# A feed-forward part scheduled batch by batch, with the router's steps between halves of its layers, and the affine step of its norm on ScalarE

**Profile.** One profiled execution on the slowest core, in us unless ns is written; L12 is line 12 of the kernel. 1 busy time (PEld: TensorE's weight loads), 2 busy tenths in 40 slices (PEclk: granted clock), 3 DMA queues, 4 the chain that ended last, 5 costly groups with the idle time before them and its releaser, 6 DMA issues. The chain is left out here.

```text
span 608.4 us, 12219 instructions
## 1 busy us (share of the span) xinstructions
PE 502.8 (83%) x3527; PEld 351.0 (58%) x3528; DVE 385.5 (63%) x1296; ACT 235.1 (39%) x480; POOL 317.6 (52%) x368
## 2 busy tenths in 40 slices
PE   2998999989999957877997389899989636969990
PEld 1444554545545426777997144544656626959990
DVE  3787978887788745761447639741684677423454
ACT  1232676767666833331444043201032222423440
POOL 1347258944256575375456585057241475784552
PEclk9998999999989978996999599999989956998996
DMA  7167122224322113353445100000000012332253
GB/s 198 33 180 230 41 61 95 80 76 133 92 58 75 46 41 101 103 130 96 110 123 156 41 0 0 1 1 1 0 1 0 23 48 69 95 89 62 70 155 117
DMA packets 46520, 46.11 MB, mean 76 GB/s; under 512 B 8661, under 2 KB 39952, under 8 KB 46320
## 3 DMA queue, kind: packets, MB, share of 16 engines
q1 hardware_dynamic: 36384, 30.70, 18.9%
q0 software_dynamic: 4544, 9.35, 4.6%
q10 hardware_dynamic: 5536, 5.38, 2.9%
HBM read 31.68 MB, written 15.12 MB: 77 GB/s over the span
## 5 line engine op out<-in xcount | busy, mean ns | idle before, releaser
L1265 ACT ACTIVATE store<-ps 128x512 f32<-128x512 f32 x160 | 90.5, 596 | 42.2 <-PE ps L817 41.8
L1037 DVE TENSOR_REDUCE at_mx<-ps 128x1 f32<-128x512 f32 (+1 forms) x128 | 73.3, 615 | 15.8 <-PE ps L804 15.4
L475 POOL DMA_INDIRECT expert_rows<-r_rows,r_sloti x64 | 62.5, 976 | 30.6 <-issue 16.3
L802 PE MATMUL ps<-at_hats 72*128 72x512 bf16 (+3 forms) x256 | 68.9, 307 | 5.7 <-DVE at_mx L1037 4.0
L1351 POOL TENSOR_SCALAR_AFFINE_SELECT store<-store 128x512 f32<-128x512 f32 x64 | 38.9, 636 | 47.0 <-ACT store L1265 46.9
L817 PE MATMUL ps<-at_hats 74*128 74x512 bf16 (+3 forms) x256 | 60.8, 301 | 1.5 <-DMA at_hats<-at_mT 1.2
L611 POOL DMA_INDIRECT expert_results<-at_vall x39 | 39.3, 1008 | 38.8 <-DVE at_vall L553 24.3
L611 POOL DMA_INDIRECT expert_results<-store x39 | 38.9, 997 | 34.6 <-DVE store L553 23.4
L834 PE MATMUL ps<-store,at_vext 128*32 128x128 f32 (+3 forms) x512 | 49.3, 463 | 5.6 <-POOL store L1351 5.6
L804 PE MATMUL ps<-c_mask_q_bf,c_ident_bf 128*128 128x128 bf16 x256 | 50.3, 222 | 0.0
L585 PE MATMUL ps<-at_vall,at_hats 128*128 128x128 f32 x312 | 44.8, 290 | 3.1 <-issue 1.5
(11 more groups left out here) (310 smaller groups left out, 1027.6 us busy)
## 6 DMA issues: line engine op xcount, KB each, us to landing
at_hats<-parts SPq DMA_DIRECT2D x48, 96.0 KB
at_hats<-parts SPq DMA_DIRECT2D x16, 288.0 KB
moe_w<-moe_w_dram SPq DMA_DIRECT2D x8, 512.0 KB, 4.4
store<-ssm_tables_dram SPq DMA_DIRECT2D x35, 86.0 KB
at_vall<-expert_rows SPq DMA_DIRECT2D x39, 64.5 KB
store<-expert_rows SPq DMA_DIRECT2D x39, 64.5 KB
at_hats<-expert_results SPq DMA_DIRECT2D x8, 256.0 KB, 3.5
sm_gates<-expert_results SPq DMA_DIRECT2D x8, 256.0 KB, 3.5
```

The costliest lines, as they stand in the source:

```text
L475: pool.indirect_dma_start(self.xs_dram[:, :], bass.IndirectOffsetOnAxis(self.sloti[:, n, k:k + 1], 0), self.rows[:, k, n, :], None).then_i ...
L802: pe.matmul(bankA(n)[:, col:col + (t + 1) * P], hatq[0:MROW, slot, h, t * P:(t + 1) * P], hatk[0:MROW, slot, h, 0:(t + 1) * P], start=True ...
L1037: m = dve.tensor_reduce(mx[:, u % 2, t, h:h + 1], bankA(n)[:, 0:(t + 1) * P], AX.X, ALU.max)
L1265: act.activation(pt[:, u % 2, j // 2, S * (j % 2):S * (j % 2 + 1)], bankB(n), ACT.Exp).then_inc(s_e, 1)
```

**Timings so far.**

| | before |
|---|---|
| median of 3 runs | 610.2 us |
| the profiled execution, its time | 610.13 us |
| the profiled execution, its span | 608.4 us |
| PE busy | 502.8 us (83%) |
| DVE busy | 385.5 us (63%) |
| POOL busy | 317.6 us (52%) |
| ACT busy | 235.1 us (39%) |
| mean granted TensorE clock | 0.926 |

**Computes.**

```python
    # third part, its end
    y_gated = (y_proj * gate_values + concept_preserved) / 2.0
    x2 = residual + y_gated
    xn2 = _ln(x2, norm2_g, norm2_b)
    h = jax.nn.gelu(xn2 @ W1.T + b1, approximate=False)     # 128 -> 512
    return x2 + h @ W2.T + b2                               # 512 -> 128
...
# fourth part, on _layernorm(x): 8 experts, each token goes to 2
    logits = jnp.einsum('btd,ed->bte', x, Wr)
    probs = jax.nn.softmax(logits / TEMPERATURE, axis=-1)
    topk_vals, topk_idx = jax.lax.top_k(probs, TOPK)
    router_weights = topk_vals / topk_vals.sum(-1, keepdims=True)
    one_hot = jax.nn.one_hot(topk_idx, E, dtype=x.dtype)
    gate = jnp.einsum('btk,btke->bte', router_weights, one_hot)
    h = jax.nn.silu(jnp.einsum('btd,efd->btef', x, W1))
    y = jnp.einsum('btef,edf->bted', h, W2)
    out = jnp.einsum('bte,bted->btd', gate, y)
```

**Modification.** The orders of the instructions on four engines change, and the affine step after the transposes of the norm moves from a VectorE `tensor_scalar` to a ScalarE `activation`. The first batch's `hidden` goes ahead of the third batch's `spectral_out`, and each of its four chunks waits for the inverse transform's bank that it overwrites. `hidden` and `out` can be issued in halves, with router steps between them. No computation is added or dropped.

```diff
--- before.py
+++ after.py
@@ -1915,16 +1915,11 @@
             turned(1)
             second_x(0)
             turned(2)
+            ln.normalize(dve, xh2, xi, 0)
             second_x(1)
-            ln.normalize(dve, xh2, xi, 0)
             turned(3)
-
-            def affine(b):
-                dve.wait_ge(s_t2, b + 1)
-                if b >= 2:
-                    dve.wait_ge(s_h, FT * (b - 1))
-                dve.tensor_scalar(xnT2[:, b % 2, :], bankL, w["norm2_gb"][:, 0:1], w["norm2_gb"][:, 1:2],
-                                  ALU.mult, ALU.add).then_inc(s_tc2, 1)
+            ln.normalize(dve, xh2, xi, 1)
+            second_x(2)
 
             def add(b):
                 dve.wait_ge(s_o, b + 1)
@@ -1937,33 +1932,29 @@
             def expert(i):
                 experts.vector(dve, i, i % 4)
 
-            affine(0)
-            second_x(2)
-            ln.normalize(dve, xh2, xi, 1)
+            router.start(dve)
+            add(0)
+            ln.normalize(dve, xh2, xi, 2)
+            router.normalize(dve, 0)
             second_x(3)
-            affine(1)
-            ln.normalize(dve, xh2, xi, 2)
-            router.start(dve)
             ln.normalize(dve, xh2, xi, 3)
-            affine(2)
-            add(0)
-            affine(3)
-            router.normalize(dve, 0)
-            add(1)
             router.read_logits(dve, 0)
             router.first_choice(dve, 0)
+            add(1)
+            router.second_choice(dve, 0)
             router.normalize(dve, 1)
-            router.second_choice(dve, 0)
             router.slots(dve, 0)
+            router.read_logits(dve, 1)
+            router.first_choice(dve, 1)
             add(2)
-            router.choose(dve, 1)
+            router.second_choice(dve, 1)
+            router.slots(dve, 1)
+            router.plan(dve, 0)
+            add(3)
             router.normalize(dve, 2)
-            router.slots(dve, 1)
-            add(3)
-            router.plan(dve, 0)
-            router.normalize(dve, 3)
             router.choose(dve, 2)
             router.slots(dve, 2)
+            router.normalize(dve, 3)
             router.plan(dve, 1)
             expert(0)
             router.choose(dve, 3)
@@ -2067,26 +2058,34 @@
             pool.wait_ge(s_inv, B)
             router.numbers(pool)
             minus_half = c["minus_half"][:, 0, :]
-            ln.inverse_root(pool, minus_half, 0)
-            for b in range(B):
-                if b + 1 < B:
-                    ln.inverse_root(pool, minus_half, b + 1)
+
+            def add_input(b):
                 xb = x[:, tiles(b), :]
                 pool.wait_ge(ln.s_done, TPB * (b + 1))
                 pool.wait_ge(s_xb, b + 1)
                 pool.tensor_tensor(xb, xb, xi[:, tiles(b), :], ALU.add).then_inc(s_xs, 1)
+
+            ln.inverse_root(pool, minus_half, 0)
+            add_input(0)
+            ln.inverse_root(pool, minus_half, 1)
+            add_input(1)
+            ln.inverse_root(pool, minus_half, 2)
+            router.inverse_root(pool, 0)
+            add_input(2)
+            ln.inverse_root(pool, minus_half, 3)
+            add_input(3)
             def expert(i):
                 experts.results(pool, i, i % 4)
 
-            router.inverse_root(pool, 0)
             router.inverse_root(pool, 1)
             router.scatter(pool, 0, 0)
+            router.scatter(pool, 0, 1)
+            router.scatter(pool, 1, 0)
             router.inverse_root(pool, 2)
-            router.scatter(pool, 0, 1)
+            router.scatter(pool, 1, 1)
             router.inverse_root(pool, 3)
-            for group in (1, 2):
-                router.scatter(pool, group, 0)
-                router.scatter(pool, group, 1)
+            router.scatter(pool, 2, 0)
+            router.scatter(pool, 2, 1)
             pool.drain()
             for i in range(4, 8):
                 expert(i)
@@ -2150,11 +2149,24 @@
                     act.activation(hid[:, b % 2, f, :], bankH(f), ACT.Gelu,
                                    bias=w["b1"][:, f:f + 1]).then_inc(s_hg, 1)
 
+            def affine2(b):
+                act.wait_ge(s_t2, b + 1)
+                if b >= 2:
+                    act.wait_ge(s_h, FT * (b - 1))
+                act.activation(xnT2[:, b % 2, :], bankL, ACT.Identity, bias=w["norm2_gb"][:, 1:2],
+                               scale=w["norm2_gb"][:, 0:1]).then_inc(s_tc2, 1)
+
+            affine2(0)
             gelu(0)
+            affine2(1)
             gelu(1)
-            router.copies(act, 0)
+            router.copy_T(act, 0)
+            affine2(2)
+            router.copy_rows(act, 0)
             gelu(2)
-            router.copies(act, 1)
+            router.copy_T(act, 1)
+            affine2(3)
+            router.copy_rows(act, 1)
             gelu(3)
             router.copies(act, 2)
             router.copies(act, 3)
@@ -2312,7 +2324,7 @@
             for b in range(B):
                 back(NQ - 1, b, 0)
                 back(NQ - 1, b, 1).then_inc(s_inv, 1)
-                if b:
+                if 0 < b < 3:
                     spectral_out(b - 1)
 
             def transposed2(b):
@@ -2323,54 +2335,64 @@
                     mm = pe.transpose(bankL[:, t * P:(t + 1) * P], xh2[:, b * TPB + t, :], c["ident"][:, :])
                 mm.then_inc(s_t2, 1)
 
-            def hidden(b):
+            def hidden(b, chunks=range(FT)):
                 pe.wait_ge(s_tc2, b + 1)
-                for f in range(FT):
+                for f in chunks:
                     if b:
                         pe.wait_ge(s_hg, FT * (b - 1) + f + 1)
+                    else:
+                        pe.wait_ge(s_ad, 2 * (f + 1))
                     pe.matmul(bankH(f), w["w1"][:, f * P:(f + 1) * P], xnT2[:, b % 2, :],
                               start=True, stop=True).then_inc(s_h, 1)
 
-            def out(b):
+            def out(b, part=range(TPB)):
                 pe.wait_ge(s_hg, FT * (b + 1))
                 if b:
                     pe.wait_ge(s_x, b)
-                for t in range(TPB):
+                for t in part:
                     for f in range(FT):
                         mm = pe.matmul(bankO[:, t * P:(t + 1) * P], hid[:, b % 2, f, t * P:(t + 1) * P],
                                        w["w2"][:, f, :], start=(f == 0), stop=(f == FT - 1))
-                mm.then_inc(s_o, 1)
+                if TPB - 1 in part:
+                    mm.then_inc(s_o, 1)
 
             def expert(i):
                 experts.tensor(pe, i, i % 4)
 
+            first, second = range(0, 2), range(2, 4)
             transposed2(0)
-            spectral_out(B - 1)
             hidden(0)
+            spectral_out(2)
+            out(0)
             transposed2(1)
             hidden(1)
+            spectral_out(3)
+            pe.wait_ge(s_x2, 3)
+            router.transposes(pe, 0)
             transposed2(2)
-            out(0)
+            out(1, first)
+            pe.wait_ge(s_x2, B)
+            router.logits(pe, 0)
+            out(1, second)
+            hidden(2, first)
+            router.ranks(pe, 0)
+            hidden(2, second)
+            router.transposes(pe, 1)
             transposed2(3)
-            hidden(2)
-            pe.wait_ge(s_x2, B)
-            router.transposes(pe, 0)
-            out(1)
-            router.logits(pe, 0)
-            hidden(3)
-            router.transposes(pe, 1)
-            out(2)
-            router.ranks(pe, 0)
+            out(2, first)
             router.logits(pe, 1)
+            out(2, second)
+            hidden(3, first)
+            router.ranks(pe, 1)
+            hidden(3, second)
             out(3)
-            router.ranks(pe, 1)
             pe.wait_ge(s_tc2, B)
             router.totals(pe, 0)
             router.transposes(pe, 2)
             router.logits(pe, 2)
-            router.transposes(pe, 3)
             router.ranks(pe, 2)
             router.totals(pe, 1)
+            router.transposes(pe, 3)
             router.logits(pe, 3)
             pe.wait_ge(s_x, B)
             expert(0)
```

**Estimate beforehand.** The second router plan was taken as the bound, moving from 497.28 to 502.1 us; all behind it would end 4.8 us later, taken as 4 because earlier rows save a little, giving 614 us, range 606 to 620.

**After the run.** The edit cost 2.3% of the run time.

The changed kernel took 621.68 us (median of 10 runs, 618.33 to 626.1), the kernel before 606.83 us beside it: a ratio of 1.023, 95% interval 1.0187 to 1.0273. It is slower, by 14.9 us where 4 were forecast, and 621.68 us lies above the range of 606 to 620.

The account below looks back on a forecast made before the run.

Parts of the forecast that it names:

- What bounds the stage: Expert tiles wait for VectorE's second router plan, at 497.28 us before; TensorE and GpSimd have slack in front of it.
- the earlier row scatters: GpSimd, group 0: first row scatter at about 470.5 instead of 477.56 us, off the path because tiles need the plans.
- The tail behind the last output layer: VectorE from 486.7 us: plan 3.0, add 1.9, normalization 1.1, exposed logits 3.5, choice 4.8, normalization 1.1; second plan at 502.1.
- the end of the last output layer: TensorE, feed-forward part: the last layer was put to end at 486.5 us, against 482.1 before.
- The stops: TensorE's queue waits at both rank steps until VectorE has chosen, about 3 and 2.5 us.
- The way to the other side: Rank stops cost nothing, group 2's logits overlap, last layer ends near 480, tiles start sooner: about 605 us; no separate chance.

**Why the forecast had the direction right and the size wrong.**

The forecast was 614 us, 4 us slower than the 610.2 known of the kernel before, with a range of 606 to 620; measured were 621.68 us against 606.83 beside it, 14.9 us slower, a ratio of 1.023.

**The main cause.** TensorE's list of instructions stops at the ranks of groups 0 and 1, which the change put into the middle of batch 2's and batch 3's hidden layers, until VectorE has chosen the experts: 4.75 and 2.42 us in the trace. The last output layer ends 11.1 us later than before, and that is nearly all of the 11.8 by which the router's second plan, for which the expert tiles wait, comes later. Behind the first stop TensorE runs at 1.2 GHz (granted clock 0.51 from 472 to 478 us). With nothing but the rank steps, and the transposes and logits beside them, moved to where the choices are ready, the kernel took 1.002 of the time before (0.9976 to 1.0064), where the changed kernel took 1.023 and, timed again, 1.0312, each beside the kernel before; the stops were then 0.22 us and none, and the last output layer ended 9.5 us earlier, of the 11.5 by which it had come late (both counted from a line just ahead of the change).

**What bounds the stage: right.** The forecast said that all hangs on the second plan, and that the earlier row scatters lie off the path. The first row scatter came at 474.45 instead of 477.56 us (470.5 was forecast), and the first result scatter at 527.53 instead of 515.72. From the second plan to the first result scatter it was 18.4 us in both kernels.

**The tail behind the last output layer: right.** The first plan ahead of the last add, then the add, the normalization of group 2, its exposed transposes and logits, its choice and the normalization of group 3 were put at 15.6 us up to the second plan (486.5 to 502.1); measured were 15.9 (493.2 to 509.1). With the add and that normalization put back ahead of the plan it was 10.9 us, so against that order this one costs 5 us, and 3.6 where the rank steps had been moved too. Against the kernel before it cost only 0.8: there the same stretch took 15.2 us, because VectorE reached the last add 3.8 us after that layer's end, held by other work.

**The step that failed: the end of the last output layer.** It was put at 486.5 us, the 482.1 of before with stops of about 3 and 2.5 us at the rank steps and a gain of about 1 us that it does not spell out, and with no term for TensorE's clock; it was 493.2. The second stop had the size forecast (2.42). For the missing 6.7 us the trace shows three terms:

- 2.4 us: the first hidden layer took 6.09 us, not the 3.70 of the second. TensorE had been idle for 2.96 us before the transposes, waiting for VectorE's normalization, which came no earlier than before; with that idle stretch filled the layer took 3.99 us. The layer started 2.4 us earlier than before and ended only 0.7 earlier (448.3 against 449.1 us), so most of the head start that the new order gives batch 0 went into the clock.
- 1.7 us: the first stop was 4.75, not 3 us. VectorE's own new order is part of it: between the two halves of group 0's choice it adds batch 1 and takes its moments, 1.9 us (468.24 to 470.17).
- 2.7 us: the clock behind that stop. Half a hidden layer took 3.75 instead of 1.88 us, and two groups of transposes 1.7 instead of 0.9 from start to start.

These add up to 6.8, though the forecast had no sum of its own to hold them against. The stops had been seen; what was missing was the clock, which the forecast put at nothing: here the first stop was paid twice, as the wait and as half speed afterwards. With products that nobody reads in the idle stretches, and the waits left as they were, the last layer ended 5.1 us earlier, counted from the same line, and the kernel took 1.0095 (1.0055 to 1.0135) of the time before. So the clock alone made nearly half of the 11.5 us by which the layer came late, and the stops and the order the rest; the ratios (1.0095 against 1.023 and 1.0312) give the filling somewhat more than 5.1 us.

The Trainium skill, page "TensorE: Matmul & The Clock Gate", section "HAM oscillation — how this bites in real kernels", describes the same thing where matrix products wait for DMA: the wait lets the clock drop, and the next burst starts slow. This trace agrees for a wait on another engine, with a granted clock of 0.51 behind 4.75 us of idleness and 1.00 in the same place once it was filled.

**The affine step on ScalarE** was given no price in the forecast, and it has none: in the kernel before, with that part alone moved, the ratio was 1.0007 (0.9967 to 1.0047). Its table load (1.28 us) now stands behind the first affine step, but ScalarE then still waited 0.86 us for TensorE.

**The way to the other side** in the forecast, about 605 us if the rank stops cost nothing and group 2's logits overlapped, is nearly a kernel that can be had: with the rank steps later, and the add and the normalization back ahead of the plan, it took 0.9959 (0.9918 to 0.9999), where 605 of 610.2 would be 0.991. So the batch by batch order did no harm in itself, and gave less than 1%.

**What stays open.** In times counted from a line just ahead of the change, the changed kernel's span ends 11.5 us late in one profile and 14.2 in another, which fits the timed 14 to 19 us only roughly. The same unchanged code reaches that line between 415.4 and 426.8 us in the profiles, so terms under 3 us were read from the traces and not from the timings. The changed kernel was not timed on the chip of the four runs that reordered it or filled its idle time, so a comparison of its ratio with theirs crosses chips; each single ratio compares two kernels on one chip.

**What to carry to other kernels.**

Before a small step that needs another engine's result is put between halves of a large one in TensorE's queue, work out when that result exists, from that engine's own order; everything behind the step waits for it. Then add a term for the clock: in this kernel the products behind a stop of 4.75 us ran at half speed for some 5 us in every profile, those behind 2.4 us in two of three, and a layer that started 2.4 us earlier out of an idle stretch ended 0.7 us earlier. And before a step is moved ahead of others, look at what it waits for: the first normalization could not come earlier, and moving other work behind it only left two engines idle for 3 us. Behind the last big layer, put the work that feeds a longer chain (here the add and the normalization) ahead of work that can wait (the plan).

**What was not expected of the hardware.**

- The same stop of 2.42 us before the same instructions left the clock high in one execution (last output layer 3.84 us) and low in another (6.08 us), and a stop of 2.45 us left it low in a third (6.05 us, with the tail order changed): granted clock 1.00, 0.61 and 0.61 while that layer ran. Stops of 4.75 us were followed by the low clock each time they stood idle: the half layer took 3.75 us in all three profiles with them (4.75, 4.75 and 4.77 us).
- Some small VectorE operations became longer while GpSimd ran a 128x512 add: one comparison of 128x32 took 1.04 us (466.27 to 467.31) instead of 0.19, while GpSimd added from 466.00 to 467.27. A reduction of the same 128x32 at 466.05, during the same add, took its usual 0.19. The four normalizing operations at 457.28 took 2.06 us instead of 1.11, GpSimd adding from 457.22 to 458.49. What the two engines compete for is open; no run here tests it.
